# Moving the next chunk's load and transposes forward, and letting SiLU items into every drain point, in an eight-core attention and feed-forward kernel

## The chip, the cores and the metric

One Trainium2 chip, all eight NeuronCores, one launch. Every core runs the same program on its own data: four sequences of 8192 tokens, each cut in two halves, one half per core. The metric is the device time in microseconds (us) of the slowest core. There is no exchange between cores; the second half of a sequence recomputes the first half's running sums by itself (the prefix stage).

## The reference

```python
q = elu_feature_map(proj(Wq)); k = elu_feature_map(proj(Wk)); v = proj(Wv)   # elu(x)+1, 16 heads of 64
def step(carry, qkv):
    kv_sum = kv_sum + einsum('bhd,bhe->bhde', k_i, v_i)
    k_sum = k_sum + k_i
    out_i = einsum('bhd,bhde->bhe', q_i, kv_sum) / (sum(q_i * k_sum) + EPS)
attn = scan(step) @ Wo.T
x = layernorm(x + attn)
h = layernorm(x) * gamma + beta
y = silu(h @ dequant(fc1_q, fc1_scales) + fc1_bias)          # 1024 -> 4096
z = y @ dequant(fc2_q, fc2_scales) + fc2_bias                # 4096 -> 1024
x = layernorm(x + (x + 0.5 * z))
```

## The kernel before

A core holds 4096 own tokens as 32 chunks of 128. It works in two stages.

**Prefix stage** (`for c in range(n_pref)`, to about 522 us): keys and values of the 32 chunks of the preceding half, summed into the state, with the dequantization of both feed-forward weights beside it. The change does not touch it.

**Own stage** (`for c in range(n_own)`), 32 chunks. Each chunk is one long chain that goes back and forth between the engines:

1. `x_load_transpose`: GpSimd issues the load of the chunk's x into `xa` or `xb`, by turns (L292); TensorE turns it over in 8 matmuls against the identity (L295) into banks c and d of `PS1`; ScalarE copies it out to `x_fma` (L299). There is one `x_fma`.
2. Q: 16 matmuls (L692) into banks a and b of `PS1`, and its three ScalarE passes (L698 to L702).
3. K and V: 32 matmuls (`kv_mms`, L327) into all four banks of `PS0`. Then `elu_v`: three ScalarE passes on K (L335 to L339), `khat` (L343), and the copy of V (L347), both on VectorE.
4. `khat` turned over (L710), the running key sum (L724, L728), and on VectorE the denominators down to `qp_tm` (L714 to L743).
5. `qp_tm` turned over (L750), copied (L754); then twice 8 heads: scores (L759) into banks a and b of `PS0`, mask (L764), 16 matmuls (L775, L780).
6. `attn` copied out (L786), `state_update` (L357 to L392, in `PS0`), the output projection (L792, 16 matmuls into banks a and b of `PS1`).
7. The residual `r_sb` on VectorE (L798), which reads those banks and the chunk's `xa` or `xb`; then the layer norm: small VectorE steps, `Ln` and `Exp` on ScalarE (L414, L416), the normalized row on ScalarE (L421), and a VectorE pass (L812).

The feed-forward part works on four chunks at once. After every fourth chunk `emit_b_super` puts 44 items in a list, `B_QUEUE`:

- P0 to P3 (`apply_prep`, L456, ScalarE) and E0 to E3 (`apply_pe`, L466 on TensorE into banks c and d of `PS1`, then 8 ScalarE passes L472): the second layer norm, turned over into `h_fm`.
- eight F1 items (`fc1_item`, L514 and L520): 4 groups of 8 matmuls, by turns in banks a and b of `PS0`, each group followed by a SiLU on ScalarE. Each has the mark `has_silu`.
- sixteen F2 items (`fc2_item`, L533): 16 matmuls into banks c and d of `PS0`, then a VectorE pass into `z_sb` (L540 or L544); the last four have three more VectorE passes each (L549 to L557).
- weight loads on SyncE, w1 (L489) and w2 (L500).

They come in the order P, E, two w1, then four times: w2, F1, w1, F1, w1, four F2.

`drain_b(n)` takes up to n items from the list's head and writes them into the program where it is called. There are five such **places** in a chunk: place 1 behind `elu_v`, place 2 behind the key sum's matmuls, place 3 between the first half's mask and its 16 matmuls, place 4 behind `state_update`, place 5 at the chunk's end. Places 1 to 4 are called with `silu_ok=False`: there `drain_b` stops when the head is an F1 item. The number n per place is worked out anew in each chunk from the length of the list and the chunks that are left. In front of every fourth chunk everything that is left is drained in one go (here called the **burst**), followed by `final_block` (the last layer norm and the output, L567 to L579) and the next `emit_b_super`.

The engines execute strictly in the order written. A helper class adds semaphore waits from the buffers and PSUM banks (names such as `p1a`) that each operation reads and writes.

Of the kernel before, what the change touches and what calls it, by code (L numbers as in the profile page):

```python
# [44 lines left out]
class Sched:  # L45
# [20 lines left out]
    def op(self, engine, build, reads=(), writes=(), dma=False, sem=None, label=""):  # L66
        if dma:
            base = sem or DMA_SEM[engine]
            sem = base + str(self.lane[base])
            self.lane[base] = (self.lane[base] + 1) % self.NLANES  # L70
            inc = 16
        else:
            sem = ENG_SEM[engine]
            inc = 1
        waits = {}
        def add_wait(mark):
            if mark is None:
                return
            s, v = mark
            if not dma and s == sem and engine == "tensor":  # L80
                return
            if waits.get(s, 0) < v:
                waits[s] = v
        for b in reads:
            add_wait(self._mark(b)["w"])
        for b in writes:
            m = self._mark(b)
            add_wait(m["w"])
            for rm in m["r"]:
                add_wait(rm)  # L90
        fl = []
        for s, v in waits.items():
            key = (engine, s)
            if self.floor.get(key, 0) < v:
                fl.append((s, v))
                self.floor[key] = v
        self.counts[sem] += inc
        mark = (sem, self.counts[sem])
        for b in reads:
            self._mark(b)["r"].append(mark)  # L100
        for b in writes:
            m = self._mark(b)
            m["w"] = mark
            m["r"] = []
        self.ops[engine].append((tuple(fl), build, sem, inc, label))
        return mark
# [27 lines left out]
def build_program():  # L134
    n_pref, n_own, n_b = STAGES
    nc = bass.Bass("TRN2", target_bir_lowering=False)

    xo_h = nc.dram_tensor("xo", [TOK, D], F32, kind="ExternalInput")
# [27 lines left out]
    with ExitStack() as ctx:  # L166
# [40 lines left out]
        xa = A("xa", [128, D], BF16)  # L207
        xb = A("xb", [128, D], BF16)
# [82 lines left out]
        def x_load_transpose(src_h, c, xbuf, xname, tg):  # L291
            op("gpsimd", lambda e: e.dma_start(out=xbuf[:], in_=src_h.ap()[128 * c:128 * c + 128, :]),  # L292
               dma=True, writes=[xname])
            for d in range(8):
                op("tensor", lambda e, d=d: e.matmul(PS[tg][:, 1024 + 128 * d:1152 + 128 * d],  # L295
                                                     xbuf[:, 128 * d:128 * d + 128], ident[:],
                                                     start=True, stop=True),
                   reads=[xname, "ident"], writes=banksr(tg, 1024 + 128 * d, 1152 + 128 * d))
            op("scalar", lambda e: e.copy(out=x_fma[:], in_=PS[tg][:, 1024:2048]),  # L299
               reads=[bank(tg, 2), bank(tg, 3)], writes=["x_fma"])  # L300
# [23 lines left out]
        def kv_mms(g, xfm, xfmn):  # L324
            for d in range(8):
                for s in range(4):
                    op("tensor", lambda e, d=d, s=s, xfm=xfm: e.matmul(  # L327
                        PS[g][:, 512 * s:512 * s + 512],
                        xfm[:, 128 * d:128 * d + 128],
                        wqkv[:, 3072 * d + D + 512 * s: 3072 * d + D + 512 * s + 512],  # L330
                        start=(d == 0), stop=(d == 7)),
                       reads=[xfmn, f"wqkv{d}"], writes=[bank(g, s)])
# [17 lines left out]
        def elu_v(g):  # L350
            elu_acts(g)
            khat_add()
            v_evac(g)
# [71 lines left out]
        B_QUEUE = []  # L425
# [24 lines left out]
        def emit_b_super(sc):  # L450
# [45 lines left out]
            for q in range(4):  # L496
# [8 lines left out]
                for gi in range(2):  # L505
                    mg = 2 * q + gi
                    w1r, w1rn = (w1r_a, "w1r_a") if mg % 2 == 0 else (w1r_b, "w1r_b")
                    def fc1_item(mg=mg, w1r=w1r, w1rn=w1rn):
                        for mm in range(4):
                            m = 4 * mg + mm  # L510
                            yb = bank(0, m % 2)
                            lo = 512 * (m % 2)
                            for d in range(8):
                                op("tensor", lambda e, mm=mm, d=d, lo=lo, w1r=w1r: e.matmul(  # L514
                                    PS0[:, lo:lo + 512],
                                    w1r[:, 128 * (8 * mm + d):128 * (8 * mm + d) + 128],
                                    h_fm[:, 512 * d:512 * d + 512],
                                    start=(d == 0), stop=(d == 7)),
                                   reads=[w1rn, "h_fm"], writes=[yb])
                            op("scalar", lambda e, m=m, lo=lo: e.activation(  # L520
                                out=y_fm[:, 512 * (m % 8):512 * (m % 8) + 512], in_=PS0[:, lo:lo + 512],
                                func=AF.Silu, bias=b1_s[:, m:m + 1]),
                               reads=[yb, "b1_s"], writes=["y_fm"])
                    fc1_item.has_silu = True
                    bq(fc1_item)
                    if mg + 2 < 8:
                        bq(w1_load(mg + 2))
# [53 lines left out]
                       dma=True, reads=["out_s"], writes=["out"])  # L581
            PENDING[0] = final_block

        def drain_b(n, silu_ok=True):
            for _ in range(min(n, len(B_QUEUE))):
                if not silu_ok and getattr(B_QUEUE[0], "has_silu", False):
                    return
                B_QUEUE.pop(0)()

        def deq_src_issue(cc):  # L590
# [87 lines left out]
        for c in range(n_own):  # L678
# [7 lines left out]
            budget = (len(B_QUEUE) + rem - 1) // rem if B_QUEUE else 0  # L686
            b3 = (budget + 2) // 3
            xbuf, xname = (xa, "xa") if c % 2 == 0 else (xb, "xb")
            x_load_transpose(xo_h, c, xbuf, xname, 1)
            for d in range(8):  # L690
                for s in range(2):
                    op("tensor", lambda e, d=d, s=s: e.matmul(  # L692
# [11 lines left out]
            op("vector", lambda e: e.tensor_tensor(out=qhat[:], in0=t2[:], in1=t1[:], op=ALU.add),  # L704
               reads=["t2", "t1"], writes=["qhat"])
            kv_mms(0, x_fma, "x_fma")
            elu_v(0)
            drain_b(b3, silu_ok=False)
            for d in range(8):
                op("tensor", lambda e, d=d: e.matmul(PS1[:, 1024 + 128 * d:1152 + 128 * d],  # L710
                                                     khat[:, 128 * d:128 * d + 128], ident[:],
# [10 lines left out]
            for s in range(2):  # L722
# [6 lines left out]
                                                     ksr_b[:, 512 * s:512 * s + 512],  # L729
                                                     start=False, stop=True),  # L730
                   reads=["ones_fb", "ksr_b"], writes=[bk])
            drain_b(b3, silu_ok=False)
            op("vector", lambda e: e.tensor_tensor(out=t2[:], in0=PS1[:, 0:1024], in1=qhat[:], op=ALU.mult),
               reads=["p1a", "p1b", "qhat"], writes=["t2"])
            op("vector", lambda e: e.tensor_reduce(out=dr32[:, 0:16],
# [20 lines left out]
            for half in range(2):  # L756
                for h in range(8 * half, 8 * half + 8):
                    fo = 128 * (h // 2)
                    op("tensor", lambda e, h=h, fo=fo: e.matmul(  # L759
                        PS0[:, 128 * (h % 8):128 * (h % 8) + 128],  # L760
                        k_fm[:, 128 * h:128 * h + 128], qp_fm[:, fo:fo + 128],
                        start=True, stop=True),
                       reads=["k_fm", "qp_fm"], writes=banksr(0, 128 * (h % 8), 128 * (h % 8) + 128))
                op("vector", lambda e: e.tensor_tensor(  # L764
                    out=st_m.ap().rearrange("p (h t) -> p h t", t=128),
                    in0=PS0.ap()[:, 0:1024].rearrange("p (h t) -> p h t", t=128),
                    in1=umask.ap().unsqueeze(1).to_broadcast([128, 8, 128]),
                    op=ALU.mult),
                   reads=["p0a", "p0b", "umask"], writes=["st_m"])
                if half == 0:  # L770
                    drain_b(b3, silu_ok=False)
                for h in range(8 * half, 8 * half + 8):
                    pb, fo = 64 * (h % 2), 128 * (h // 2)
                    bk = "p1a" if h // 2 < 4 else "p1b"
                    op("tensor", lambda e, h=h, pb=pb, fo=fo: e.matmul(  # L775
                        PS1[pb:pb + 64, fo:fo + 128],
                        v_tm[:, 64 * h:64 * h + 64], st_m[:, 128 * (h % 8):128 * (h % 8) + 128],
                        start=True, stop=False),
                       reads=["v_tm", "st_m"], writes=[bk])
                    op("tensor", lambda e, h=h, pb=pb, fo=fo: e.matmul(  # L780
                        PS1[pb:pb + 64, fo:fo + 128],
                        state_b[:, 64 * h:64 * h + 64],
                        qp_fm[:, fo:fo + 128],
                        start=False, stop=True),
                       reads=["state_b", "qp_fm"], writes=[bk])
            op("scalar", lambda e: e.copy(out=attn[:], in_=PS1[:, 0:1024]),  # L786
               reads=["p1a", "p1b"], writes=["attn"])
            state_update(0, prefix=False)
            drain_b(b3, silu_ok=False)
            for d in range(8):  # L790
                for s in range(2):
                    op("tensor", lambda e, d=d, s=s: e.matmul(  # L792
# [109 lines left out]
```

How the kernel before makes its waits and increments, by code:

```python
    def replay(self, engine, eng, sems):  # L123
        for fl, build, sem, inc, label in self.ops[engine]:
            for s, v in fl:
                eng.wait_ge(sems[s], v)
            if build is not None:
                build(eng).then_inc(sems[sem], inc)
```

## Time and profile before

| what | value |
|---|---|
| median of 2 runs | 3437.81 us (3436.32 to 3439.31) |
| the profiled execution: its time | 3438.55 us |
| its span, slowest core (core 2) | 3437.0 us |
| spans of the eight cores | 3414.4 to 3437.0 us |
| mean granted TensorE clock of core 2 | 0.813 of 2.4 GHz |
| TensorE matmuls busy | 2145.2 us, 62% |
| VectorE busy | 1242.9 us, 36% |
| ScalarE busy | 872.1 us, 25% |

The profile is of one execution. Times are in us from the span's start. Idle time "before" an instruction group, with a releaser, is time in which that engine had that instruction next and waited for the named one. No engine is full, so the question at each step is which wait ends last.

### The profile page before, as it was taken

Reading aid. Unit: us, or ns where it says so; the run is one execution under the profiler, and the core shown is the slowest. Engines: PE = TensorE matmul, PEld = TensorE weight load, DVE = VectorE, ACT = ScalarE, POOL = GpSimd, SP = SyncE. Lnnn points to the kernel's source line nnn. Section 1 sums busy time; section 2 is a strip of 40 time slices with the busy share of each in tenths; the row PEclk is TensorE's granted clock in tenths of the full one; section 3 lists DMA queues with packets and bytes.
Section 4 is the critical chain, followed back from the end, with each engine's and each line's share of the span. In section 5 each row is a group of like instructions: output and inputs, shape, how many; then the busy total and the mean of one; then the engine's idle time right before and its main releaser. Section 6 shows DMA issues by size and latency. Waiting matters only on the chain.

```text
span 3437.0 us, 31334 instructions; the slowest of 8 cores (3414.4 to 3437.0 us)
## 1 busy us (share of the span) xinstructions
PE 2145.2 (62%) x11268; PEld 979.5 (28%) x11268; DVE 1242.9 (36%) x1724; ACT 872.1 (25%) x1160; POOL 64.7 (2%) x126
## 2 busy tenths in 40 slices
PE   1777765556684568555755576566746683666485
PEld 0333322223232233232323232233322231333132
DVE  1555563343315331434144323332333314223414
ACT  0222222233212321242114211422142213222321
POOL 1000000000000000000000000000000000000000
PEclk9988886766897779767986789778967896888798
DMA  9767762000142004300421022212220132221232
GB/s 181 194 203 219 209 173 58 7 7 4 31 123 74 7 19 110 98 7 16 109 71 35 19 66 80 69 19 64 74 77 16 43 98 74 52 52 49 73 107 66
DMA packets 171884, 262.17 MB, mean 76 GB/s; under 512 B 40659, under 2 KB 114387, under 8 KB 169684
## 3 DMA queue, kind: packets, MB, share of 16 engines
q1 hardware_dynamic: 154164, 201.38, 20.9%
q0 software_dynamic: 17568, 58.79, 7.7%
q8 instruction: 92, 1.51, 0.2%
q14 instruction: 60, 0.49, 0.1%
HBM read 251.82 MB, written 33.55 MB: 83 GB/s over the span
## 4 chain that ended last, share of the span: by engine, by line
PE 48%; DVE 19%; DMA 11%; ACT 11%; issue 7%; another core or an unknown queue 2%; SPq 1%; DVEq 0%; ACTq 0%
PE PS L514 12%; PE PS L533 12%; PE PS L327 7%; DMA w1d<-wsl_a 5%; PE PS L692 5%; PE PS L792 5%; DMA w2d<-wsl_c 4%; DVE z_sb L544 3%; DVE st_m L764 2%; ACT h_fm L472 2%; DMA out<-out_s 2%; PE PS L759 2%; PE PS L775 1%; DVE t L802 1%
## 5 line engine op out<-in xcount | busy, mean ns | idle before, releaser
L327 PE MATMUL PS<-wqkv,x_fma 128*128 128x512 bf16 x1536 | 372.5, 400 | 13.9 <-DVE state_f L362 6.0
L533 PE MATMUL PS<-w2r_a,y_fm 128*128 128x512 bf16 x1024 | 249.9, 388 | 204.1 <-DVE z_sb L544 111.1
L520 ACT ACTIVATE y_fm<-PS,b_s 128x512 bf16<-128x512 f32 x256 | 175.9, 687 | 654.3 <-PE PS L514 640.6
L544 DVE TENSOR_TENSOR z_sb<-PS,z_sb 128x1024 f32<-128x1024 f32 x96 | 117.5, 1224 | 589.2 <-PE PS L533 577.1
L692 PE MATMUL PS<-wqkv,x_fma 128*128 128x512 bf16 x512 | 160.5, 483 | 254.5 <-ACT x_fma L299 254.5
L514 PE MATMUL PS<-h_fm,w1r_a 128*128 128x512 bf16 x1024 | 252.3, 407 | 62.0 <-ACT y_fm L520 58.2
L514 PE MATMUL PS<-h_fm,w1r_b 128*128 128x512 bf16 x1024 | 237.3, 391 | 28.6 <-ACT y_fm L520 28.6
L533 PE MATMUL PS<-w2r_b,y_fm 128*128 128x512 bf16 x1024 | 244.7, 382 | 0.0
L327 PEld LDWEIGHTS PS<-wqkv,x_fma 128*128 128x128 bf16 x1536 | 154.8, 102 | 229.2 <-issue 68.6
L533 PEld LDWEIGHTS PS<-w2r_a,y_fm 128*128 128x128 bf16 x1024 | 92.5, 98 | 359.5 <-issue 271.9
L704 DVE TENSOR_TENSOR qhat<-t,t 128x1024 bf16<-128x1024 bf16 x32 | 22.2, 692 | 428.5 <-ACT t L702 428.5
L335 ACT ACTIVATE t<-PS 128x1024 bf16<-128x1024 f32 x64 | 65.5, 1024 | 404.9 <-PE PS L327 396.9
L514 PEld LDWEIGHTS PS<-h_fm,w1r_a 128*128 128x128 bf16 x1024 | 105.1, 104 | 203.9 <-issue 100.2
L792 PE MATMUL PS<-wo_s,attn 128*128 128x512 bf16 x512 | 160.3, 483 | 0.2 <-ACT attn L786 0.2
L692 PEld LDWEIGHTS PS<-wqkv,x_fma 128*128 128x128 bf16 x512 | 58.5, 119 | 346.7 <-issue 319.5
L764 DVE TENSOR_TENSOR st_m<-PS,umask 128x1024 bf16<-128x1024 f32 x64 | 78.4, 1225 | 199.7 <-PE PS L759 162.8
L514 PEld LDWEIGHTS PS<-h_fm,w1r_b 128*128 128x128 bf16 x1024 | 102.4, 100 | 158.4 <-issue 45.1
L750 PE MATMUL PS<-ident,qp_tm 128*128 128x128 bf16 x256 | 32.9, 305 | 178.0 <-DVE qp_tm L743 152.6
L327 PE MATMUL PS<-wqkv,x_fmb 128*128 128x512 bf16 x512 | 124.3, 394 | 22.7 <-DVE ksr_f L381 11.0
L533 PEld LDWEIGHTS PS<-w2r_b,y_fm 128*128 128x128 bf16 x1024 | 101.2, 99 | 124.5 <-issue 6.6
L472 ACT ACTIVATE h_fm<-PS,betC_s,gamC_s 128x128 bf16<-128x128 f32 x256 | 117.0, 457 | 65.5 <-PE PS L466 43.9
L754 ACT CAST qp_fm<-PS 128x1024 bf16<-128x1024 f32 x32 | 32.4, 1011 | 361.6 <-PE PS L750 361.6
(140 smaller groups left out, 2494.0 us busy)
## 6 DMA issues: line engine op xcount, KB each, us to landing
w2r_a<-w2d SPq DMA_DIRECT2D x32, 1024.0 KB, 5.8
w2r_b<-w2d SPq DMA_DIRECT2D x32, 1024.0 KB, 7.1
out<-out_s SPq DMA_DIRECT2D x32, 512.0 KB, 2.9
s1b_a<-fc1sb SPq DMA_DIRECT2D x4, 2048.0 KB, 10.2
s2b_a<-fc2sb SPq DMA_DIRECT2D x16, 512.0 KB, 8.6
s2b_b<-fc2sb SPq DMA_DIRECT2D x16, 512.0 KB, 4.2
g1a<-fc1q POOLq DMA_DIRECT2D x4, 2048.0 KB, 12.1
g2a<-fc2q POOLq DMA_DIRECT2D x16, 512.0 KB, 4.8
```

The costliest lines, as they stand in the source:

```text
L327: op("tensor", lambda e, d=d, s=s, xfm=xfm: e.matmul(PS[g][:, 512 * s:512 * s + 512], xfm[:, 128 * d:128 * d + 128], wqkv[:, 3072 * d + D ...
L335: op("scalar", lambda e: e.activation(out=t1[:], in_=PS[g][:, 0:1024], func=AF.Relu, scale=-1.0), reads=[bank(g, 0), bank(g, 1)], writes=[ ...
L472: op("scalar", lambda e, d=d, t=t: e.activation(out=h_fm[:, 512 * d + 128 * t:512 * d + 128 * t + 128], in_=PS1[:, 1024 + 128 * d:1152 + 1 ...
L514: op("tensor", lambda e, mm=mm, d=d, lo=lo, w1r=w1r: e.matmul(PS0[:, lo:lo + 512], w1r[:, 128 * (8 * mm + d):128 * (8 * mm + d) + 128], h_ ...
L520: op("scalar", lambda e, m=m, lo=lo: e.activation(out=y_fm[:, 512 * (m % 8):512 * (m % 8) + 512], in_=PS0[:, lo:lo + 512], func=AF.Silu, b ...
L533: op("tensor", lambda e, m=m, s=s, rbuf=rbuf: e.matmul(PS0[:, 1024 + 512 * s:1536 + 512 * s], y_fm[:, 512 * (m % 8) + 128 * t: 512 * (m % ...
L544: op("vector", lambda e, t=t: e.tensor_tensor(out=z_sb[:, D * t:D * t + D], in0=PS0[:, 1024:2048], in1=z_sb[:, D * t:D * t + D], op=ALU.ad ...
L692: op("tensor", lambda e, d=d, s=s: e.matmul(PS1[:, 512 * s:512 * s + 512], x_fma[:, 128 * d:128 * d + 128], wqkv[:, 3072 * d + 512 * s: 30 ...
L759: op("tensor", lambda e, h=h, fo=fo: e.matmul(PS0[:, 128 * (h % 8):128 * (h % 8) + 128], k_fm[:, 128 * h:128 * h + 128], qp_fm[:, fo:fo + ...
L764: op("vector", lambda e: e.tensor_tensor(out=st_m.ap().rearrange("p (h t) -> p h t", t=128), in0=PS0.ap()[:, 0:1024].rearrange("p (h t) -> ...
L775: op("tensor", lambda e, h=h, pb=pb, fo=fo: e.matmul(PS1[pb:pb + 64, fo:fo + 128], v_tm[:, 64 * h:64 * h + 64], st_m[:, 128 * (h % 8):128 ...
L792: op("tensor", lambda e, d=d, s=s: e.matmul(PS1[:, 512 * s:512 * s + 512], attn[:, 128 * d:128 * d + 128], wo_s[:, 1024 * d + 512 * s: 102 ...
```

## The change

It has two parts.

1. In chunk c, the x load, the 8 transposes and the copy to `x_fma` are no longer at the chunk's head. They are for chunk c+1 now, and stand in chunk c right behind `kv_mms` and ahead of `elu_v`. Only chunk 0 still does its own at its head.
2. `has_silu` and `silu_ok` are gone: F1 items may be drained at all five places.

```diff
-                    fc1_item.has_silu = True
                     bq(fc1_item)
...
-        def drain_b(n, silu_ok=True):
+        def drain_b(n):
             for _ in range(min(n, len(B_QUEUE))):
-                if not silu_ok and getattr(B_QUEUE[0], "has_silu", False):
-                    return
                 B_QUEUE.pop(0)()
...
-            x_load_transpose(xo_h, c, xbuf, xname, 1)
+            if c == 0:
+                x_load_transpose(xo_h, 0, xbuf, xname, 1)
...
             kv_mms(0, x_fma, "x_fma")
+            if c + 1 < n_own:
+                xb2, xn2 = (xa, "xa") if (c + 1) % 2 == 0 else (xb, "xb")
+                x_load_transpose(xo_h, c + 1, xb2, xn2, 1)
             elu_v(0)
-            drain_b(b3, silu_ok=False)
+            drain_b(b3)
...
```

The three other places with `silu_ok=False` change in the same way.

Where the items stand, by place (places parted by a bar; "b" is the burst behind the chunk; loads left out):

| chunks | before | after |
|---|---|---|
| 4, 8, 12, 16 | P0, P1, E0, P2, E1 in places 1 to 5 | the same |
| 5, 9, 13, 17 | P3, E2, E3 in places 1 to 3 | the same |
| 6, 10, 14, 18 | place 5: F1 | place 2: F1; place 4: F1 |
| 7, 11, 15, 19 | place 5: F1; b: 6 F1, 16 F2 | one F2 in each of places 1 to 4; b: 6 F1, 12 F2 |
| 20, 24 | P and E items | the same |
| 21, 25 | place 5: F1 | F1 / F1 / F2 / 2 F2 / F2 |
| 22 | place 5: F1 | F1 / none / F1 / none / F2 |
| 23 | 2 F2 / 2 F2 / none / none / F1; b: 5 F1, 12 F2 | F2 / F2 / F2 / none / F1; b: 3 F1, 8 F2 |
| 26 | place 5: F1 | F1 / F1 / 2 F2 / 2 F2 / F1 |
| 27 | as 23 | none / F1 / none / F2 / F2; b: 2 F1, 6 F2 |
| 28 | P and E; place 5: 2 F1 | P and E; place 3: F1; place 4: F1, F2; place 5: 3 F2 |
| 29 | place 1: 4 F2; place 5: 2 F1 | 2 F1 / 2 F2 / 2 F2 / 2 F1 / 2 F2 |
| 30 | place 1: 4 F2; place 5: 2 F1 | 2 F2 / F1 / F1, F2 / 2 F2 / F2 |
| 31 | place 1: 4 F2; place 5: 2 F1, 2 F2; b: 2 F2 | none |

TensorE in the middle of chunk 6 and at its end, before: L357, L376 are the state update, L792 the output projection, `h_fm,w1r` the F1 item, L295 the transposes of the next x, L692 the next Q.

```order
L357 MATMUL PS<-v_tm,khat 64x64 x16
L376 MATMUL PS<-khat,ones_c 1x512 x2
L792 MATMUL PS<-wo_s,attn 128x512 x16
L514 MATMUL PS<-h_fm,w1r_a 128x512 x32
L295 MATMUL PS<-ident,xb 128x128 x8
L692 MATMUL PS<-wqkv,x_fma 128x512 x16
L327 MATMUL PS<-wqkv,x_fma 128x512 x32
L710 MATMUL PS<-ident,khat 128x128 x8
```

The same place after the change (the projection is L793 now, Q L690, F2 L532, and `khat` is turned over in L711), on into chunk 7:

```order
L357 MATMUL PS<-v_tm,khat 64x64 x16
L376 MATMUL PS<-khat,ones_c 1x512 x2
L514 MATMUL PS<-h_fm,w1r_b 128x512 x32
L793 MATMUL PS<-wo_s,attn 128x512 x16
L690 MATMUL PS<-wqkv,x_fma 128x512 x16
L327 MATMUL PS<-wqkv,x_fma 128x512 x32
L295 MATMUL PS<-ident,xa 128x128 x8
L532 MATMUL PS<-w2r_a,y_fm 128x512 x8
L532 MATMUL PS<-w2r_b,y_fm 128x512 x8
L711 MATMUL PS<-ident,khat 128x128 x8
```

An F1 item has gone ahead of the projection, Q follows the projection directly, the transposes (of chunk 8's x) stand behind K and V, and an F2 item stands between them and the `khat` transposes.

TensorE behind the key sum's matmuls of chunk 6 (place 2), after; before, L750 followed L728 directly:

```order
L725 MATMUL PS<-khat,umask 128x512
L729 MATMUL PS<-ksr_b,ones_fb 128x512
L514 MATMUL PS<-h_fm,w1r_a 128x512 x32
L751 MATMUL PS<-ident,qp_tm 128x128 x8
L760 MATMUL PS<-qp_fm,k_fm 128x128 x8
```

The F1 item stands where TensorE used to wait for `qp_tm`.

ScalarE around the end of a chunk with E1 in place 5, after:

```order
L414 ACTIVATE stx<-stx 128x1
L416 ACTIVATE stx<-stx 128x1
L421 ACTIVATE x_s,bty<-r_sb,stx 128x1024
L472 ACTIVATE h_fm<-PS,betC_s,gamC_s 128x128 x8
L696 ACTIVATE t_49<-PS 128x1024
L698 ACTIVATE t_50<-t1_49 128x1024
L700 ACTIVATE t_49<-PS 128x1024
L299 CAST x_fma<-PS 128x1024
L335 ACTIVATE t_49<-PS 128x1024
```

The copy to `x_fma` has moved from between L472 and Q's first pass (L698 before, L696 now) to right ahead of K's first pass, L335.

## Rows read from the trace of the kernel before

**Rows 1.** The page's costliest groups, the row of the Q matmuls.

```profile
L692 PE MATMUL PS<-wqkv,x_fma 128*128 128x512 bf16 x512 | 160.5, 483 | 254.5 <-ACT x_fma L299 254.5
```

**Rows 2.** Windows: from:to, span, busy us of each engine, granted clock, DMA share, GB/s.

```profile
717.80:2156.40 1438.60, 909.28 (x4704) 421.89 (x4704) 494.31 (x680) 381.78 (x528) 8.44 (x16) 0.80 0.20 53
2156.40:2874.10 717.70, 453.17 (x2353) 209.46 (x2354) 246.68 (x340) 195.58 (x268) 4.23 (x8) 0.81 0.21 56
571.70:619.30 47.60, 26.03 (x159) 12.88 (x160) 19.52 (x30) 10.87 (x13) 0.53 (x1) 0.72 0.04 6
915.10:1051.80 136.70, 108.44 (x486) 46.49 (x485) 33.56 (x40) 22.26 (x33) 0.53 (x1) 0.99 0.33 87
```

**Rows 3.** Timeline, chunk 0's end and chunk 1: start, us, engine, line [idle before, releaser].

```profile
564.28 0.61 PE L295 MATMUL PS<-ident,xb 128*128 128x128 bf16 x8
564.62 1.23 DVE L798 SCALAR_TENSOR_TENSOR r_sb<-PS,xa 128x1024 f32<-128x1024 f32 x1 [1.58 <-PE PS L295]
...
570.44 0.99 ACT L299 CAST x_fma<-PS 128x1024 bf16<-128x1024 f32 x1
...
571.68 5.59 PE L692 MATMUL PS<-wqkv,x_fma 128*128 128x512 bf16 x16 [6.80 <-ACT x_fma L299]
...
583.95 1.02 ACT L335 ACTIVATE t<-PS 128x1024 bf16<-128x1024 f32 x1 [3.30 <-PE PS L327]
...
588.18 0.61 PE L710 MATMUL PS<-ident,khat 128*128 128x128 bf16 x8 [4.00 <-DVE khat L343]
...
596.32 1.01 PE L750 MATMUL PS<-ident,qp_tm 128*128 128x128 bf16 x8 [6.51 <-DVE qp_tm L743]
```

**Rows 4.** Timeline, chunk 4's end, with E1 in place 5.

```profile
758.91 1.23 DVE L798 SCALAR_TENSOR_TENSOR r_sb<-PS,xa 128x1024 f32<-128x1024 f32 x1 [1.84 <-PE PS L466]
...
771.10 1.44 PE L692 MATMUL PS<-wqkv,x_fma 128*128 128x512 bf16 x3 [1.35 <-ACT x_fma L299]
```

**Rows 5.** Timeline, chunk 6's end, with F1 in place 5.

```profile
861.01 3.62 PE L514 MATMUL PS<-h_fm,w1r_a 128*128 128x512 bf16 x16
...
867.27 1.28 ACT L520 ACT_TABLE_LOAD   x1
...
868.57 1.47 ACT L520 ACTIVATE y_fm<-PS,b_s 128x512 bf16<-128x512 f32 x2
869.40 5.22 PE L514 MATMUL PS<-h_fm,w1r_a 128*128 128x512 bf16 x16 [4.77 <-ACT y_fm L520]
...
876.61 3.61 PE L692 MATMUL PS<-wqkv,x_fma 128*128 128x512 bf16 x16 [1.55 <-ACT x_fma L299]
```

**Rows 6.** Timeline, the end of the burst behind chunk 7, and chunk 8.

```profile
1049.87 1.89 PE L533 MATMUL PS<-w2r_b,y_fm 128*128 128x512 bf16 x8
...
1077.74 0.99 ACT L299 CAST x_fma<-PS 128x1024 bf16<-128x1024 f32 x1
...
1094.10 1.02 ACT L339 ACTIVATE t<-PS 128x1024 bf16<-128x1024 f32 x1
```

**Rows 7.** Timeline, inside the burst: an F1 item, and the starts of two F2 items.

```profile
956.14 7.07 PE L514 MATMUL PS<-h_fm,w1r_b 128*128 128x512 bf16 x32
...
969.57 1.89 PE L533 MATMUL PS<-w2r_a,y_fm 128*128 128x512 bf16 x8 [1.55 <-DVE z_sb L544]
...
974.73 1.89 PE L533 MATMUL PS<-w2r_a,y_fm 128*128 128x512 bf16 x8 [1.55 <-DVE z_sb L544]
```

**Rows 8.** Timeline, chunk 23: two F2 items in place 1, two in place 2.

```profile
2335.87 3.57 PE L533 MATMUL PS<-w2r_a,y_fm 128*128 128x512 bf16 x8 [5.14 <-DVE v_tm L347]
...
2346.63 0.61 PE L710 MATMUL PS<-ident,khat 128*128 128x128 bf16 x8
...
2358.36 1.22 DVE L733 TENSOR_TENSOR t<-PS,qhat 128x1024 bf16<-128x1024 f32 x1
```

**Rows 9.** DMA issues: out<-in, queue, count, KB each, median us to landing.

```profile
xa<-xp POOLq DMA_DIRECT2D x16, 256.0 KB, 9.2
...
xb<-xo POOLq DMA_DIRECT2D x16, 256.0 KB, 3.8
```

More of the change, by code:

```diff
@@ L731, in build_program @@
                    reads=["ones_fb", "ksr_b"], writes=[bk])
-            drain_b(b3, silu_ok=False)
+            drain_b(b3)
             op("vector", lambda e: e.tensor_tensor(out=t2[:], in0=PS1[:, 0:1024], in1=qhat[:], op=ALU.mult),
@@ L770, in build_program @@
                 if half == 0:
-                    drain_b(b3, silu_ok=False)
+                    drain_b(b3)
                 for h in range(8 * half, 8 * half + 8):
@@ L788, in build_program @@
             state_update(0, prefix=False)
-            drain_b(b3, silu_ok=False)
+            drain_b(b3)
             for d in range(8):
```

## The prediction, made before the changed kernel ran

> **What bounds the kernel now.** I read the page's costliest groups first, then windows over the stages, then the timeline at the places where the changed lines stand.
>
> The largest wait of TensorE that one edit can reach is in [rows 1]: in front of the 32 Q groups it sat idle for 254.5 us, each time for the copy to `x_fma`. The windows say where room is [rows 2]: a chunk with no feed-forward work takes 47.6 us with TensorE busy for 26.0 of them at a granted clock of 0.72, while the burst behind chunk 7 has it busy for 108 of 137 us at 0.99. So a chunk is a chain of waits and the burst is matmul time. What the change can give is (A) a shorter chain at each chunk's boundary, and (B) feed-forward items that move out of the burst into holes of the chain.
>
> The timeline shows the boundary [rows 3]. The residual L798 starts at 564.62; Q, which only needs the banks that L798 reads and `x_fma`, starts at 571.68. In between ScalarE waits for the layer norm's small VectorE steps, does L421, and only then, at 570.44, the copy, though its transposes were done at 564.9. The copy is late because of where it stands in ScalarE's order.
>
> **A. The transposes and the copy, moved.** `x_fma` is then ready long before. Q waits for L798 alone: 1.23 us, and 0.13 more until TensorE starts, an estimate from F2, where VectorE's 1.22 us pass leaves TensorE idle for 1.55 [rows 7]. That is 564.62 + 1.36 = 565.98, so 5.7 us earlier.
>
> Q itself gets shorter. Behind 6.80 us idle it took 5.59 us; behind 1.55 us idle it took 3.61 [rows 3, 5]. The granted clock is the reason, its lower level (1.2 GHz) against the upper (2.4). With 1.4 us idle behind the projection I take 3.61: 2.0 us.
>
> Against it, the 8 transposes and the copy now stand ahead of K's first pass L335: 0.61 + 0.99 + 0.1 between = 1.7 us later, with all that follows in the chunk. Nothing hides this. The load isn't late: see the third rival. ScalarE's layer norm work now lies beside Q; it ends at 570.44 on the old scale, Q at 569.6, so Q's passes start 0.9 us late, but K and V last another 6.9 us and the three passes take 3.4, so this costs nothing. The matmuls behind them (the `khat` transposes) waited 4.0 us for ScalarE and VectorE before and will wait some 5.7.
>
> The 31 boundaries, by what stood in place 5 before:
> - 10 plain ones: 5.7 + 2.0 - 1.7 = 6.0 each, 60 us.
> - 4 with E1, whose eight passes also stood ahead of the transposes and the copy. From L798 to Q it took 12.19 us instead of 7.06 [rows 4], so 10.8 + 2.0 - 1.7 = 11.1 each, 44 us.
> - 11 with F1. Q was already fast there [rows 5], and I book F1's own price in B: 5.7 - 1.7 = 4.0 each, 44 us.
> - 6 with a burst. The last F2 matmul ends at 1051.6, then VectorE and ScalarE do `final_block` until 1077.7, and only then come copy, Q, K and V; L339 starts at 1094.10 [rows 6]. After the change, Q, K and V (3.6 + 6.9 us) run beside `final_block`, and from 1077.8 on ScalarE has only Q's three passes (3.4), the new copy (1.1) and K's first two (2.3) ahead of L339: 1084.6. That is 9.5; I take 9.3 each, 56 us.
>
> Sum of A: 204 us. Its low end: Q stays at the lower level at the 14 boundaries where I booked 2.0, less 28.
>
> **B. The items.** In a burst an F1 costs 6.9 us (32 matmuls at 0.215) and an F2 5.16, from start to start [rows 7]. In a chunk an item costs what it adds to the chain. A place behind a long wait also starts at the lower clock: 8 matmuls took 3.57 us there, not 1.89 [rows 8], so 1.7 us more.
> - Place 1. F1 needs the banks that L339 reads, so only 0.7 of the 4.0 us wait is covered: 6.9 + 1.7 - 0.7 = 7.9. Two F2 items held the `khat` transposes until 2346.63, which without them would have started 1.2 us ahead of the first F2 (v is copied just behind `khat`): 12 us [rows 8], so 7.0 for the first, 5.2 for each more.
> - Place 2. TensorE waits here 6.5 us for `qp_tm` [rows 3]: F1 costs 6.9 + 1.7 - 6.5 = 2.1, or 0.9 where the clock is up. An F2's VectorE pass stands ahead of L733: 2.8, each more 5.2.
> - Place 3. F2: 3.6 less the 1.5 us mask wait, and some lower clock: 2.1 to 3.3. F1 needs the banks that the mask reads: 8.2.
> - Place 4. F1: 7.0. F2 waits for `state_update`'s last VectorE read of its bank, 2.6 us: 6.3, more than in the burst.
> - Place 5. F1 cost 876.61 - 861.01 = 15.6 against 7.4 without [rows 3, 5]: 8.2. Its third group waits 4.77 us for a SiLU that stands behind the layer norm on ScalarE. That wait hid behind the copy before. Now it does not: 12. One F2: 3.
>
> With the table of places (before against after, all in us):
> - Four sets on chunks 4 to 19: 8.2 for F1 in place 5 and a burst longer by 28.8 (one F1 with its wait and four F2), against 2.1 + 7.0 for two F1 and 20 for four F2: 8 each, 33 in all. Of the 20.6 us that four F2 leave the burst with, 20 come back at once.
> - Chunks 20 to 23: 36 + 36 of burst against 56: 16.
> - Chunks 24 to 27: 37 + 54 against 71: 20.
> - Chunks 28 to the end: 168 us of items and of waits at the end against 150: 18.
> Sum of B: 87 us for some 700 moved matmuls, about a third of it for F1 in place 2 and for F2 in places 3 and 5.
>
> The bounds of B: if every moved matmul ran at the lower clock, 700 x 0.215 = 150 us more, so B = -63. If all first items in places 2 and 3 were free and filled places kept the clock up for the matmuls behind them (a chunk's small groups take about 1.0 us each at the lower level, 0.61 at the upper [rows 3]; some 2 us a chunk, 32 chunks), 87 + 60. I take 87, since the places priced from rows (1, 2, 5) are most of it.
>
> **Table loads.** The mark that goes kept SiLUs together. Each switch between SiLU and Exp loads a table, 1.28 us, and the SiLU starts 0.02 us behind it [rows 5]. In ScalarE's order I count 39 switches before and 41 after: 2.6 us.
>
> The Trainium skill, "ScalarE: Activation LUTs", section "What ACT_TABLE_LOAD costs", gives 2.66 us a switch, load and drain, and its advice is to finish one table set's work before switching, which speaks against this change. The load's 1.28 us agrees with the trace; the 0.02 us shows no drain behind it. By the page's price it would be 5.3 us instead of 2.6. The advice bites little, since each chunk needs Exp and had its SiLUs in place 5 anyway.
>
> **The sum.** 204 + 87 - 2.6 = 288. Against the profiled execution's 3438.55 us (0.7 above the median of the runs): 3150 us.
>
> **Rivals.**
> 1. *The items give nothing.* They run at the lower clock between waits, and late SiLUs hold up the chain's own copies. For it: chunks are granted 0.72, bursts 0.99 [rows 2], and two F2 in place 1 cost 12 us against 10.3. Against it: the hole in front of L750 is real. A alone: 3438.6 - 204 = 3234 us.
> 2. *The clock stays up.* With Q, K and V directly behind the projection and items in the holes, the matmuls that now run at the lower level, the projection and the small groups too, run at the upper. For it: Q at 3.61 us behind F1. Against it: the 4 to 6 us waits stay in most chunks. It adds 75 us: 3075 us.
> 3. *Slower: the x load ends the chain.* The load of x for c+1 must wait for chunk c-1's L798, since it takes the same buffer. Before, it had a whole chunk; now the transposes come 0.1 + 3.6 + 6.9 = 10.6 us behind that L798, and K's passes stand behind the copy on ScalarE. Issue 0.6 and landing 3.8 us [rows 9] leave 6 us. Under the prefix stage's traffic the same load took 9.2 [rows 9], and one behind an 8 us F1 in place 5 has more room. It decides from a landing time of 10 us on; at 19 the 9.3 us average gain of a boundary is used up; at 21.5 the kernel takes 3510 us. The weight loads would have to crowd it in nearly every chunk, and the DMA share is 0.2 [rows 2].
>
> **Chances.** The forecast 0.74, the first rival 0.13, the second 0.08, the third 0.05. A measurement of this kernel can tell about 2% (69 us) from no change: faster by more has 0.95 (the forecast and the first two), within 2% 0.02 (the third, mild), slower 0.03 (the third, in full). The range: from 3080, just above the second rival's time, to 3245, just past the first's; some 0.15 is left out.
>
> **What would show it.** Right: the idle time in front of the Q matmuls falls from 254.5 to about 45 us, with L798 as releaser, and their busy time from 160 to under 130; a plain chunk takes 41 to 42 us; L335 comes 1.7 us later behind K and V; the window from 717.8, 1438.6 us long, loses 4 x 38 us, the next, 717.7 us long, 82 [rows 2]; in `final_block` TensorE works for 11 us. Wrong: Q waits for a DMA or keeps 5.6 us; the small groups' and F1's matmuls behind places 2 to 4 show double durations throughout; F1 in place 2 delays L750 by more than 4 us; L299 waits for its transposes with TensorE idle ahead of them.

## The result, and the profile after

The changed kernel is faster: ratio 0.9181 to the kernel before, with a 95% interval of 0.9145 to 0.9217. Against 3438 us that is 3156; the profiled execution took 3159.5 us. Forecast were 3150 (3080 to 3245). In some executions of both kernels a whole die ran at a lower clock; the ratio leaves these out, and the medians over all executions, 3243.9 and 3470.3 us, do not.

The page's groups after the change, the rows of the Q matmuls and of the projection (columns as in [rows 1]):

```profile
L793 PE MATMUL PS<-wo_s,attn 128*128 128x512 bf16 x512 | 133.4, 420 | 1.2 <-ACT attn L787 1.2
L690 PE MATMUL PS<-wqkv,x_fma 128*128 128x512 bf16 x512 | 115.7, 379 | 27.5 <-DVE r_sb L799 26.2
```

The wait for `x_fma` of [rows 1], 254.5 us, is 27.5 now, nearly all for L799 (the residual, L798 before), and the Q matmuls are busy for 115.7 instead of 160.5 us. The forecast asked for about 45 and for under 130; the wait is shorter than that because 13 of the 32 Q groups stand directly behind an item and wait for nothing. The projection, for which the forecast booked nothing, got shorter too. Its row before:

```profile
L792 PE MATMUL PS<-wo_s,attn 128*128 128x512 bf16 x512 | 160.3, 483 | 0.2 <-ACT attn L786 0.2
```

Where the time went, in windows from projection to projection (the projection of chunks 4, 20 and 28; it comes after the point where a burst's tail meets the chain, which the start of Q no longer does). Before:

```profile
524.70:753.60 228.90, 126.66 (x774) 63.34 (x774) 90.81 (x134) 58.13 (x73) 2.11 (x4) 0.70 0.08 18
753.60:2197.20 1443.60, 910.96 (x4729) 423.49 (x4729) 497.25 (x686) 391.53 (x547) 8.44 (x16) 0.80 0.21 56
2197.20:2925.60 728.40, 455.82 (x2355) 209.94 (x2352) 243.78 (x335) 198.76 (x276) 4.23 (x8) 0.80 0.21 55
2925.60:3437.00 511.40, 321.92 (x1547) 142.90 (x1546) 155.96 (x207) 121.16 (x167) 1.05 (x2) 0.84 0.24 67
```

After:

```profile
524.30:723.60 199.30, 117.63 (x782) 62.63 (x782) 91.20 (x134) 58.68 (x74) 2.11 (x4) 0.79 0.09 21
723.60:2014.00 1290.40, 876.48 (x4729) 411.80 (x4729) 496.82 (x686) 388.74 (x547) 8.44 (x16) 0.84 0.24 62
2014.00:2690.30 676.30, 462.50 (x2434) 210.46 (x2433) 246.64 (x340) 209.57 (x289) 4.23 (x8) 0.83 0.24 62
2690.30:3157.90 467.60, 298.58 (x1459) 132.27 (x1457) 152.44 (x201) 110.67 (x155) 1.05 (x2) 0.84 0.26 70
```

The gains are 29.6, 153.2, 52.1 and 43.8 us, 279 in all, where the forecast had 288. The first window has no feed-forward items but P0, P1, E0 and P2, which stand alike in both kernels, and is part A alone: its four boundaries, booked as plain ones, had 24 us in the forecast. In the second the forecast has four sets of 38 us, 152. The third and the fourth have to be taken together, 96 us where the forecast's parts left 110, since after the change two F1 and one F2 of chunk 28 stand ahead of the line between them (2434 matmuls against 2355).

The prediction had named other windows, from the start of Q of chunk 4 to that of chunk 20 and on to that of chunk 28. By these 172.2 us went (1438.6 to 1266.4; 152 forecast), of which some 17 are only Q of chunk 20 starting ahead of `final_block`, and 72.8 (717.7 to 644.9; 82 forecast). In the latter both ends have moved alike, so 9 us are missing in chunks 20 to 27.

The granted clock rose from 0.70 to 0.79 in the first window and from 0.80 to 0.84 in the second, and TensorE's busy time fell by 34 us in the second for the same 4729 matmuls: this is time at the upper clock level instead of the lower.

The chunk boundary after the change, chunks 1 and 2, answers to [rows 3]:

```profile
604.91 1.23 DVE L799 SCALAR_TENSOR_TENSOR r_sb<-PS,xb 128x1024 f32<-128x1024 f32 x1 [0.84 <-PE PS L793]
...
606.29 1.02 PE L690 MATMUL PS<-wqkv,x_fma 128*128 128x512 bf16 x4 [1.56 <-DVE r_sb L799]
...
616.65 0.61 PE L295 MATMUL PS<-ident,xb 128*128 128x128 bf16 x8
617.35 1.01 ACT L299 CAST x_fma<-PS 128x1024 bf16<-128x1024 f32 x1 [3.37 <-PE PS L295]
618.26 1.03 ACT L335 ACTIVATE t<-PS 128x1024 bf16<-128x1024 f32 x1
...
622.60 1.01 PE L711 MATMUL PS<-ident,khat 128*128 128x128 bf16 x8 [5.35 <-DVE khat L343]
```

From the residual to Q it is 1.38 us (1.36 forecast, 7.06 before). L335 stands behind transposes and copy, and 5.35 us are waited in front of the `khat` transposes (4.00 before). A plain chunk takes 41.0 us (41 to 42 forecast, 47.6 before):

```profile
606.30:647.30 41.00, 24.19 (x159) 12.72 (x160) 19.59 (x30) 10.77 (x13) 0.53 (x1) 0.79 0.05 7
```

The end of the burst behind chunk 7 after the change, answers to [rows 6]:

```profile
990.42 1.89 PE L532 MATMUL PS<-w2r_b,y_fm 128*128 128x512 bf16 x8
...
992.14 3.62 PE L690 MATMUL PS<-wqkv,x_fma 128*128 128x512 bf16 x16
...
1002.50 0.61 PE L295 MATMUL PS<-ident,xb 128*128 128x128 bf16 x8
...
1016.23 1.24 ACT L574 ACTIVATE out_s<-r_s,btx 128x1024 f32<-128x1024 f32 x1 [3.17 <-DMA out<-out_s]
...
1024.19 1.02 ACT L339 ACTIVATE t<-PS 128x1024 bf16<-128x1024 f32 x1
```

Q, K and V run at once behind the last F2, beside `final_block`; then TensorE stands idle until the `khat` transposes, since ScalarE reaches Q's passes only behind `final_block`'s last pass at 1016.23. From the start of what follows the burst's last matmul (Q at 992.14; before, the transposes at 1051.60) to L339 it is 32.1 us, against 42.5 before: 10.4 gained, 9.3 to 9.5 forecast. In `final_block` TensorE works for 11.0 us, as forecast.

Place 2 of chunk 6, with its F1:

```profile
793.75 1.89 PE L514 MATMUL PS<-h_fm,w1r_a 128*128 128x512 bf16 x8
794.00 1.28 ACT L520 ACT_TABLE_LOAD   x1 [6.25 <-PE PS L514]
...
795.79 1.23 DVE L744 TENSOR_TENSOR qp_tm<-qhat,dr 128x1024 bf16<-128x1024 bf16 x1
796.12 3.61 PE L514 MATMUL PS<-h_fm,w1r_a 128*128 128x512 bf16 x16 [0.48 <-ACT y_fm L520]
...
799.57 0.61 PE L751 MATMUL PS<-ident,qp_tm 128*128 128x128 bf16 x8
```

`qp_tm` is ready at 797.02 and would have released L751 some 0.14 us later, the step that [rows 3] and chunk 1 after the change show; F1 holds it until 799.57, 2.4 us, and L751 then takes 0.61 us and not 1.01: it ran at the upper clock level.

### The profile page after: what moved, and what is told of

The parts are those of the page before. It is cut to its first block, busy times and chain, and to the rows that moved or that the text cites. A ratio compares the mean times of both kernels' runs of the same rounds, so it can differ in the third digit from the quotient of the medians.

```text
span 3157.9 us, 31216 instructions; the slowest of 8 cores (3136.2 to 3157.9 us)
## 1 busy us (share of the span) xinstructions
PE 2085.2 (66%) x11268; PEld 957.3 (30%) x11268; DVE 1242.4 (39%) x1724; ACT 870.2 (28%) x1162; POOL 64.7 (2%) x126
## 3 DMA queue, kind: packets, MB, share of 16 engines
q8 instruction: 92, 1.51, 0.2%
## 4 chain that ended last, share of the span: by engine, by line
PE 48%; DVE 18%; DMA 12%; ACT 11%; issue 7%; another core or an unknown queue 2%; SPq 1%; DVEq 0%; ACTq 0%
PE PS L514 14%; PE PS L532 13%; PE PS L327 6%; DMA w1d<-wsl_a 5%; DMA w2d<-wsl_c 5%; PE PS L793 4%; DVE z_sb L543 3%; PE PS L690 3%; DVE st_m L765 2%; DMA out<-out_s 2%; ACT h_fm L472 2%; PE PS L760 2%; DVE r_s L552 1%; DVE u_s L548 1%
## 5 line engine op out<-in xcount | busy, mean ns | idle before, releaser
L532 PE MATMUL PS<-w2r_a,y_fm 128*128 128x512 bf16 x1024 | 280.2, 423 | 217.3 <-DVE z_sb L543 107.4
L327 PE MATMUL PS<-wqkv,x_fma 128*128 128x512 bf16 x1536 | 377.1, 403 | 24.9 <-DVE z_sb L543 7.1
L532 PE MATMUL PS<-w2r_b,y_fm 128*128 128x512 bf16 x1024 | 253.3, 392 | 0.0
L327 PEld LDWEIGHTS PS<-wqkv,x_fma 128*128 128x128 bf16 x1536 | 155.3, 102 | 245.6 <-issue 88.7
L532 PEld LDWEIGHTS PS<-w2r_a,y_fm 128*128 128x128 bf16 x1024 | 99.8, 105 | 383.7 <-issue 307.9
L711 PE MATMUL PS<-ident,khat 128*128 128x128 bf16 x256 | 27.7, 273 | 203.0 <-DVE khat L343 199.3
L335 ACT ACTIVATE t<-PS 128x1024 bf16<-128x1024 f32 x64 | 65.7, 1026 | 322.0 <-PE PS L327 304.0
L532 PEld LDWEIGHTS PS<-w2r_b,y_fm 128*128 128x128 bf16 x1024 | 104.4, 102 | 135.5 <-issue 26.4
L472 ACT ACTIVATE h_fm<-PS,betC_s,gamC_s 128x128 bf16<-128x128 f32 x256 | 116.9, 457 | 68.0 <-PE PS L466 46.0
L793 PE MATMUL PS<-wo_s,attn 128*128 128x512 bf16 x512 | 133.4, 420 | 1.2 <-ACT attn L787 1.2
L690 PE MATMUL PS<-wqkv,x_fma 128*128 128x512 bf16 x512 | 115.7, 379 | 27.5 <-DVE r_sb L799 26.2
L343 DVE TENSOR_TENSOR khat<-t,t 128x1024 bf16<-128x1024 bf16 x64 | 43.6, 681 | 192.2 <-ACT t L339 192.2
L751 PE MATMUL PS<-ident,qp_tm 128*128 128x128 bf16 x256 | 29.1, 281 | 119.4 <-DVE qp_tm L744 101.6
L539 DVE COPY z_sb<-PS 128x1024 f32<-128x1024 f32 x32 | 39.2, 1224 | 164.6 <-PE PS L532 142.9
```

The source lines that it names most:

```text
L327: op("tensor", lambda e, d=d, s=s, xfm=xfm: e.matmul(PS[g][:, 512 * s:512 * s + 512], xfm[:, 128 * d:128 * d + 128], wqkv[:, 3072 * d + D ...
L335: op("scalar", lambda e: e.activation(out=t1[:], in_=PS[g][:, 0:1024], func=AF.Relu, scale=-1.0), reads=[bank(g, 0), bank(g, 1)], writes=[ ...
L343: op("vector", lambda e: e.tensor_tensor(out=khat[:], in0=t2[:], in1=t1[:], op=ALU.add), reads=["t2", "t1"], writes=["khat"])
L472: op("scalar", lambda e, d=d, t=t: e.activation(out=h_fm[:, 512 * d + 128 * t:512 * d + 128 * t + 128], in_=PS1[:, 1024 + 128 * d:1152 + 1 ...
L532: op("tensor", lambda e, m=m, s=s, rbuf=rbuf: e.matmul(PS0[:, 1024 + 512 * s:1536 + 512 * s], y_fm[:, 512 * (m % 8) + 128 * t: 512 * (m % ...
L690: op("tensor", lambda e, d=d, s=s: e.matmul(PS1[:, 512 * s:512 * s + 512], x_fma[:, 128 * d:128 * d + 128], wqkv[:, 3072 * d + 512 * s: 30 ...
```

## The experiments

The runs named here were each timed beside the kernel before, and ratios are to that kernel. One hundredth of a ratio is 34 us. The part ahead of chunk 0's projection is the same in all kernels, yet it took the slowest cores of the profiles 552 to 567 us. So some ten us between the totals of two profiles say nothing of an edit, and where that matters I give the **own time** instead, from the start of chunk 0's projection to the end of the profile (2598.3 us in the changed kernel, 279.1 less than before).

**Part 1 alone.** The mark and the test for F1 are kept, and places 1 to 4 still refuse them. Against the changed kernel:

```diff
+                    fc1_item.has_silu = True
                     bq(fc1_item)
...
-            drain_b(b3)
+            drain_b(b3, silu_ok=False)
...
```

> Only the load, transposes and copy move; F1 items stay out of places 1 to 4. Theory: the move is worth most of the gain, but an F1 left in place 5 now shows its 4.8 us wait for the SiLU behind the layer norm, so the 11 boundaries with F1 give some 0.2 us each, not 4.0: 204 - 11 x 3.8 = 162 us, time about 3275. If the terms of the prediction simply add: 3235. Rival (the items are the gain, the move nothing): above 3340.

Ratio 0.9505 (0.9489 to 0.9520): 170 us, some 3268. The move is worth most of the gain but not the 204 us that I had booked. The F1 in place 5 of chunk 6 shows why:

```profile
808.71 3.62 PE L514 MATMUL PS<-h_fm,w1r_a 128*128 128x512 bf16 x16
...
816.27 1.47 ACT L520 ACTIVATE y_fm<-PS,b_s 128x512 bf16<-128x512 f32 x2
817.11 4.99 PE L514 MATMUL PS<-h_fm,w1r_a 128*128 128x512 bf16 x16 [4.78 <-ACT y_fm L520]
...
821.93 3.40 PE L693 MATMUL PS<-wqkv,x_fma 128*128 128x512 bf16 x15
```

Q follows F1 directly, but 13.2 us behind F1's start (15.6 before, [rows 5]): the SiLU's wait behind the layer norm took the place of the wait for the copy. Without F1, Q starts 1.56 us behind the projection, so F1 costs 11.7 us in this place, 12 forecast. Before the change it had cost 8.2; 3.5 us more at 11 boundaries are 38 us, and 34 are missing. The first rival's 3234 was therefore too low for what it described.

**Part 2 alone.** The kernel before, with `silu_ok` and `has_silu` taken out.

> Only the items spread; the load, transposes and copy stay at the chunk's head. Theory: an item in place 5 is still covered by the wait for the copy, so the items are worth a little more than their 87 us beside the move: 87 to 107 us, time 3332 to 3352. Rival (the items give nothing by themselves, they only use room that the move makes): 3438, no change.

Ratio 0.9815 (0.9785 to 0.9844), from two executions of 3365.8 and 3381.4 us: 64 us. That is a gain, though not clearly one of 2%, and it is less than either end of what I expected. Its group of Q matmuls:

```profile
L689 PE MATMUL PS<-wqkv,x_fma 128*128 128x512 bf16 x512 | 180.0, 529 | 294.6 <-ACT x_fma L299 294.6
```

Against [rows 1] the Q matmuls are busy for 19.5 us more. F1 in place 5 had kept the clock up for the next Q; moved to an earlier place, it no longer does, and Q starts behind 8 us of idle time. In chunks with F1 in place 4 the table load for Ln now stands in the layer norm too, in front of the copy (12 of them in all, 15.4 us):

```profile
869.92 1.28 ACT L414 ACT_TABLE_LOAD   x1 [6.49 <-DVE stx L412]
...
873.59 0.99 ACT L299 CAST x_fma<-PS 128x1024 bf16<-128x1024 f32 x1
...
874.83 5.13 PE L689 MATMUL PS<-wqkv,x_fma 128*128 128x512 bf16 x16 [8.34 <-ACT x_fma L299]
```

On the other side, the projection got shorter in this run, 136.6 us busy against 160.3, since F1 in place 4 stands directly ahead of it. All matmuls together were busy for 21 us more than before (2166.4 against 2145.2). How much of the missing gain is the clock, the table load or the items' prices was not separated.

So the two parts are not additive: 170 + 64 = 234 us apart, 282 together. Each covers a cost of the other: part 2 takes F1 out of place 5, where part 1 lays its wait bare, and part 1 takes away the idle time ahead of Q, where part 2 lets the clock fall and puts a table load.

**The copy behind K's passes.** On the changed kernel:

```diff
-                x_load_transpose(xo_h, c + 1, xb2, xn2, 1)
+                x_load_transpose(xo_h, c + 1, xb2, xn2, 1, copy=False)
             elu_v(0)
+            if c + 1 < n_own:
+                x_copy(1)
```

> The changed kernel with the copy to x_fma behind K's three ScalarE passes instead of ahead of them. Theory: the 1.7 us a chunk by which transposes and copy delay K's passes lie on the chain; with the copy behind them 0.4 us stay (the khat transposes wait for the copy to free their banks), 31 x 1.3 = 40 us less: 3118. Rival (K's passes are not on the chain): 3158, as the changed kernel.

Ratio 0.9132 (0.9070 to 0.9194), an interval that overlaps the changed kernel's (0.9145 to 0.9217): the three executions took 3120.8, 3125.1 and 3157.1 us, so the times alone don't decide. The own time is 2568.8 us, 29.5 less than in the changed kernel, where 40 were expected. In the trace L339 is K's first pass here and L343 its last, L299 the transposes, L292 the copy, L347 `khat` and L717 the `khat` transposes:

```profile
571.38 1.02 ACT L339 ACTIVATE t<-PS 128x1024 bf16<-128x1024 f32 x1 [2.59 <-PE PS L331]
571.44 0.61 PE L299 MATMUL PS<-ident,xa 128*128 128x128 bf16 x8
...
574.56 1.01 ACT L292 CAST x_fma<-PS 128x1024 bf16<-128x1024 f32 x1
574.77 0.69 DVE L347 TENSOR_TENSOR khat<-t,t 128x1024 bf16<-128x1024 bf16 x1 [5.19 <-ACT t L343]
...
575.72 1.01 PE L717 MATMUL PS<-ident,khat 128*128 128x128 bf16 x8 [3.67 <-ACT x_fma L292]
```

K's first pass starts beside the transposes, not 1.6 us behind their start as above, and the `khat` transposes come 4.3 us behind the x transposes and not 6.0. So the 1.7 us were there, and what they delayed was on the chain, but a chunk does not get 1.7 us shorter: over 31 chunks it is 1.0 us on average, and in the plain chunks 0 to 3 some 0.5.

**Items by rule.** The changed kernel, with one item per place at most and the kinds bound to places; what no place takes waits for the burst:

```diff
+        ALLOW = {1: "PE", 2: ("P", "E", "F1", "F2"), 3: ("P", "E", "F2"), 4: ("P", "E"), 5: ("P", "E", "F2")}
+        def drain_p(place):
+            took = False
+            while B_QUEUE:
+                k = B_QUEUE[0].kind
+                if k != "W":
+                    if took or k not in ALLOW[place]:
+                        return
+                    took = True
+                B_QUEUE.pop(0)()
```

> The changed kernel with at most one item per place, F1 only in place 2, F2 only in places 2, 3 and 5, nothing but P and E in places 1 and 4; the rest stays for the burst. Theory: an item's price is set by its place (F1 2 in place 2 against 7 to 8 in places 1, 3, 4 and 12 in place 5; F2 about 3 in places 2, 3 and 5 against 6 to 7 in 1 and 4), so fewer but better placed items gain some 18 us a set of four chunks instead of 8 to 20: 3112. Rival (what counts is how many items leave the burst, wherever they go): fewer leave it, so slower than the changed kernel, about 3200.

Ratio 0.8952 (0.8936 to 0.8968): 3078 us, 79 less than the changed kernel, though its bursts are longer. I had expected 46; where the other 33 come from stays open. The number of items that leave the burst is not what pays.

**The same with F1 in place 1 instead of place 2.** `ALLOW` has `1: ("P", "E", "F1"), 2: ("P", "E")`.

> The kernel of e5_place_rules with its 14 F1 items of places 2 in place 1 of the same chunks, all else equal. Theory of the places: 7.9 against 2.1 us each (e5_place_rules showed 1.8), so 14 x 6 = 84 us more than e5_place_rules: 3160. Rival (an F1 costs its TensorE time wherever it stands, and e5_place_rules gained by leaving more in the burst): 3077.

Ratio 0.9226 (0.9167 to 0.9285): 94 us slower than with F1 in place 2, 84 expected. The interval is wide, since one of the four executions took 3201.4 us and the others 3165.7 to 3171.2. The own time is 2602.7 us against 2514.0, 88.7 more: 6.3 us for each of the 14 items that moved by one place. Its place 1 in chunk 6:

```profile
796.58 1.02 ACT L339 ACTIVATE t<-PS 128x1024 bf16<-128x1024 f32 x1
797.70 0.69 DVE L343 TENSOR_TENSOR khat<-t,t 128x1024 bf16<-128x1024 bf16 x1 [6.87 <-ACT t L339]
797.74 9.47 PE L515 MATMUL PS<-h_fm,w1r_a 128*128 128x512 bf16 x32 [4.44 <-ACT t L339]
807.05 0.61 PE L721 MATMUL PS<-ident,khat 128*128 128x128 bf16 x8
```

F1 waits for L339, as the `khat` transposes do but for 0.7 us, and then takes 9.47 us (7.07 in a burst, [rows 7]), behind 4.4 us of idle time. And TensorE waits for `qp_tm` afterwards as before, 6.5 us.

From the projection of chunk 5 to that of chunk 6 (a window as in [rows 2]), with no F1 between them (part 1 alone), with one in place 2, and with one in place 1:

```profile
762.30:804.30 42.00, 25.19 (x160) 12.90 (x159) 19.54 (x30) 10.78 (x13) 0.53 (x1) 0.70 0.04 7
764.40:808.30 43.90, 32.05 (x192) 15.71 (x192) 19.60 (x30) 14.71 (x18) 0.53 (x1) 0.81 0.15 31
775.60:825.70 50.10, 33.35 (x191) 16.18 (x191) 19.61 (x30) 14.80 (x18) 0.53 (x1) 0.77 0.14 27
```

With the same stretches of chunks 10, 14 and 18 the means are 41.9, 44.0 and 49.9 us. So an F1 costs 2.1 us in place 2 and 8.0 in place 1, and 2.1 and 7.9 were forecast.

**`final_block` cut into pieces.** On the kernel with the rules, each of its four rows becomes a piece that stands behind Q's passes of one of the next four chunks:

```diff
+            if PIECES:
+                PIECES.pop(0)()
             kv_mms(0, x_fma, "x_fma")
```

> The kernel of e5_place_rules with final_block cut into its four row pieces, one of them behind the Q passes of each of the next four chunks (the last set's pieces behind F1 items), instead of all four ahead of the next chunk. Theory: at the six burst boundaries the chain ends in final_block, during which TensorE stands idle; without the pieces ScalarE starts on Q 17 us earlier, 6 x 17 + 15 at the end, less 1 to 2 us for each of the 24 pieces in a chunk: some 85 us less than e5_place_rules, 2990. Rival (the pieces only move; DVE and ACT have no room beside Q, K and V): each costs its 3.7 us in the chunk, 24 x 3.7 = 89 us, so no gain: 3077.

Ratio 0.8858 (0.8842 to 0.8873): 32 us less than with the rules, not 85. This expectation failed at the price of a piece, put at 1 to 2 us:

```profile
1000.54 1.22 DVE L568 SCALAR_TENSOR_TENSOR u_s<-z_sb,b2h_b 128x1024 f32<-128x1024 f32 x1
1001.86 1.22 DVE L572 SCALAR_TENSOR_TENSOR r_s<-u_s,x_s 128x1024 f32<-128x1024 f32 x1
1003.18 1.24 ACT L576 ACTIVATE out_s<-r_s,btx 128x1024 f32<-128x1024 f32 x1 [3.35 <-DVE r_s L572]
1004.33 0.99 ACT L299 CAST x_fma<-PS 128x1024 bf16<-128x1024 f32 x1
```

VectorE begins the piece only behind `qhat`, and ScalarE, which has the copy and K's passes next, waits 3.35 us for it. Its waits for the pieces add up to 85.0 us in this run.

**Pieces, and the copy behind K's passes.**

> e6_pieces with the copy to x_fma behind K's three passes, as in e3_copy_late. Theory: the two are nearly independent, the copy gives some 1.2 us a chunk again: 2955. Rival (the piece's ScalarE pass already holds up K's passes, so the copy's place no longer matters): as e6_pieces.

Ratio 0.8778 (0.8757 to 0.8799): 28 us less, 35 expected, and here the intervals are apart. So the piece doesn't cover the copy, and the copy's place is shown a second time.

**The piece's VectorE passes ahead of Q's passes.**

```diff
+            out_part = PIECES.pop(0)() if PIECES else None
             op("scalar", ... AF.Relu, scale=-1.0)
...
-            if PIECES:
-                PIECES.pop(0)()
+            if out_part is not None:
+                out_part()
```

> e7_all with each piece's two VectorE passes ahead of Q's ScalarE passes in the program instead of behind qhat, its ScalarE pass where it was. Theory: a piece cost 3 to 4.5 us in e6_pieces because ScalarE, on the chain there, waited 3.4 us for VectorE (84.7 us in all in e7_all); VectorE is idle ahead of Q's passes, so this wait goes: 60 to 85 us less than e7_all, about 2950. Rival (the pieces cost what they cost because of ScalarE's own pass and the room it takes): as e7_all, 3020.

Ratio 0.8548 (0.8527 to 0.8568): 2939 us, 79 less than without it, within what was expected. ScalarE's waits for the pieces, in the run before and here:

```profile
L580 ACT ACTIVATE out_s<-r_s,btx 128x1024 f32<-128x1024 f32 x32 | 39.6, 1239 | 100.6 <-DVE r_s L576 84.7 <-DMA out<-out_s 15.9
```

```profile
L583 ACT ACTIVATE out_s<-r_s,btx 128x1024 f32<-128x1024 f32 x32 | 39.6, 1236 | 28.8 <-DMA out<-out_s 14.5 <-DVE r_s L576 14.3
```

Of 84.7 us 14.3 are left, 70 us less; the own time fell by 66 us. This kernel computes all that the changed one does and takes 217 us less than it.

## Why the prediction was right, point by point

- *Q earlier by 5.7 us and shorter by 2.0.* Both shown, by the rows above and by Q's busy time: 44.8 us less, where 14 boundaries at 2.0, the six bursts (their Q took some 5.9 us before) at 2.3 and chunk 0 (5.2 before) had to give some 43.
- *A plain boundary, 6.0 us.* The window of one gives 6.6. The first window gives 29.6 us for four, where 24 were forecast. Most of that surplus is the boundary behind chunk 3, booked as plain: Q waited 9.8 us there and not 6.8, since ScalarE also had the `Ln` and `Exp` (L440, L442) that feed the P items ahead of the copy.
- *1.7 us a chunk for transposes and copy on the chain.* The delay is shown by moving the copy. Of its price 29.5 us over 31 chunks came back, 1.0 a chunk, where 1.3 were expected; the rest of the 1.7 is not shown to be a cost.
- *9.3 us at each burst boundary.* Measured 10.4 at the first.
- *Part A, 204 us.* As an amount beside part B it cannot be read off: the move gave 170 us alone and 218 with the items already spread (0.9815 against 0.9181); the items 64 alone and 112 with the move made. My split, 204 and 87, lies between. The forecast's sum held because I priced B's items for a kernel with A, but counted F1's exit from place 5 at its price before, 8.2, and not at the 11.7 that it costs beside A: of the 4.0 us a boundary that A had for it, 3.5 were really B's.
- *The prices of the places.* They held in chunks 4 to 19: 2.1 in place 2, 8.0 in place 1 (7.9 forecast), 11.7 in place 5 (12), and F1 in places 2 and 4 of the changed kernel's chunks 6, 10, 14 and 18 together 9.3 us (9.1), by the same stretches. The four F2 in places 1 to 4 of chunks 7, 11, 15 and 19 cost 19.9 us (20): from the projection ahead of them to the one behind it is 60.9 us on average, and 41.0 in a plain chunk.
- *The late, crowded chunks.* This is where the sum was too high: behind chunk 20's projection the change gave 96 us where the forecast's parts left 110, 9 of the missing 14 in chunks 20 to 27. F1 in place 1 takes 9.47 us of matmuls, where 8.6 were booked, but by the chunks' times its price was right, so it doesn't explain this. F1 in place 3, F2 in place 5 and several items in one place were not tried by themselves, and the cause stays open.
- *The sum.* 279 measured against 288 is closer than its parts: 5.6 us too little in the first window stand against 14 too much behind chunk 20. That much was luck.
- *Table loads, 39 to 41.* The trace has 41. As an amount they do not matter; part 2 alone shows that where one stands can.
- *The load of x as the slower rival.* It did not come up: the transposes never waited for a DMA. Its median to landing is 4.0 us, but the longest was 8.0, nearer to the 10 from which it would decide than I had thought.
- *The clock stays up (second rival).* In part. All 32 Q groups ran at the upper level, and the projection is busy for 133.4 us instead of 160.3. Those 27 us were in no term of the forecast; with the move alone it was 151.0, so most of them came with the items, those in place 4 above all (3.62 us for a projection directly behind one, 4.05 to 4.11 in the plain chunks). But the small groups behind the 4 to 6 us waits still took 1.01 us (L711 above).

## What to carry to other kernels

Before filling holes with queued work, price each place: which banks or buffers the item shares with the operation that ends the wait, and whether the wait is long enough. One place to the side was worth some 6 us an item here, and fewer items in the right places beat more of them by 79 us. When two edits touch the same wait, run each alone and both: one may lay bare what the other covers. And look past the engine that waits to the order of the engine it waits for: the copy stood behind the layer norm, K's passes behind the copy, and the pieces' VectorE passes behind `qhat`, and each time moving what was ready shortened the kernel.

## What the runs showed of the hardware

TensorE's granted clock made some gains larger than the waits that went. After the change all 32 Q groups ran at 2.4 GHz (3.61 us) with at most 1.56 us of idle time before them. Before it, and in the run of part 2 alone, the groups behind 6.8 to 8.4 us of idle time began at 1.2 GHz and took 5.1 to 6.3 us; an F1 behind 4.4 us took 9.47 instead of 7.07 us. Closing an idle gap of 5.2 us in chunk 1 thus gave 7.2 us.

The last wait alone does not tell the clock. At the four boundaries with E1 the kernel before waited only 1.35 to 1.51 us in front of Q, and Q still took 4.9 to 6.6 us: in chunk 4 TensorE had run little but 16 transposes in the 12.2 us since the residual started ([rows 4]).

Spreading work out of the chunk's end without closing the gap cost the Q matmuls 19.5 us and gave the projection back 23.7. Time at the upper level moved with the items, and all matmuls together took 21 us more, which I had not put in that experiment's expectation.
